# Selective-scan kernel on eight cores: B chosen by an fp32 matmul, C's rows broadcast by DMA out of the projection in SBUF, silu from ScalarE's table

### What is the reference?

```python
xc = silu(depthwise_conv3x3(ln(h) @ in_proj_w) + conv_b)   # and z, the gate
x_dbl = jnp.einsum('bkdl,kcd->bkcl', xs, x_proj_w)         # the projection
dts, Bs, Cs = x_dbl[:, :, :R], x_dbl[:, :, R:R+N], x_dbl[:, :, R+N:]
delta = jax.nn.softplus(dts @ dt_w + dt_b)
def step(h, inp):                                          # over the 64 positions
    u_l, d_l, B_l, C_l = inp
    dA = jnp.exp(d_l[..., None] * A)
    h = h * dA + (d_l * u_l)[..., None] * B_l[:, :, None, :]
    y = jnp.einsum('bkdn,bkn->bkd', h, C_l)
    return (h, y)
# y of the four directions is added, normalised, times silu(z), projected, added to the image
```

### What was edited?

- C: the bank, its bf16 matmul on TensorE and its copy on ScalarE are gone. For each step SyncE issues two DMAs; each takes one row of the projection (one partition of SBUF, 2 KB) and writes it to 64 partitions of `c_all`, 128 KB each. `c_all` has 4 slots where it had 3, and a slot is loaded again once the step that used it has been weighted.
- B: a fp32 matmul on the 32 rows of the direction, out of the projection in SBUF (`proj`), takes the place of the bf16 matmul on 96 rows.
- The three bf16 parts of the projection are gone: one copy and one subtraction less on ScalarE and VectorE, one subtraction less on GpSimd, and the 12 small DMAs of a chunk that arranged them.
- silu is one table function of ScalarE, written straight to its place, with a table load ahead of it and one behind it; the products on GpSimd (six of a chunk) are gone.
- SyncE's other transfers are placed between the steps by the same table as the other engines' work, and the projection stands one step earlier.

The diff, cut to its core:

```diff
-CRING = 3
+CRING = 4
...
         ("dt", 4): (8,), ("post", 1): (9,), ("prep", CONV_B): (11, 12, 13), ("dt", 5): (15,),
-        ("prep", RANK): (18,), ("prep", PROJ): (19,), ("dt", 0): (20,), ("dt", 1): (22,),
+        ("prep", RANK): (17,), ("prep", PROJ): (18,), ("dt", 0): (20,), ("dt", 1): (22,),
...
-        ("prep", RANK): (18,), ("prep", PROJ): (19, 20), ("dt", 0): (21,), ("dt", 1): (23,),
+        ("prep", RANK): (17,), ("prep", PROJ): (19,), ("dt", 0): (21,), ("dt", 1): (23,),
...
-        ("dt", 0): (None,), ("dt", 1): (None,), ("post", 0): (6,), ("post", 1): (10,), ("prep", PROJ): (19,),
+        ("dt", 0): (None,), ("dt", 1): (None,), ("post", 0): (6,), ("post", 1): (10,),
...
-        ("dt", 2): (1, 1, 2, 3), ("prep", CONV_A): (5, 5), ("dt", 3): (6, 6, 7, 8), ("dt", 4): (9, 9, 10, 11),
-        ("post", 1): (12, 13), ("prep", CONV_B): (15, 15), ("dt", 5): (16, 16, 17, 18),
-        ("prep", PROJ): (21,), ("dt", 0): (22, 22, 23, 24), ("dt", 1): (24, 24, 25, 26), ("prep", GATE_A): (27,),
-        ("prep", GATE_B): (28,), ("prep", VAR): (30,),
+        ("dt", 2): (1, 1, 2, 3), ("dt", 3): (6, 6, 7, 8), ("dt", 4): (9, 9, 10, 11), ("post", 1): (12, 13),
+        ("dt", 5): (16, 16, 17, 18), ("dt", 0): (22, 22, 23, 24), ("dt", 1): (24, 24, 25, 26), ("prep", VAR): (30,),
+    },
+    "sync": {
+        ("late", 0): (3,), ("prep", MEAN): (4,), ("dt", 2): (7,), ("dt", 3): (12,), ("dt", 4): (15,), ("dt", 5): (22,),
+        ("dt", 0): (28,), ("dt", 1): (30,),
     },
...
-            return c_bank if c == 0 and n in (CONV_B, RANK) else work
+            return spare if c == 0 and n in (CONV_B, RANK) else work
...
-            def copy_rows(c, directions):
-
-                sp.wait_ge(prep_pool, at(c, PP, POOL_LOW))
-                sp.sem_inc(unit_seen, 1)
-                for k in directions:
-                    if c:
-                        sp.wait_ge(c_ready, at(c - 1, NS, NPAIRS * (k + 1)))
-                    for part in range(3):
-                        sp.dma_start(rows[32 * part:32 * part + 32, k, :],
-                                     parts[32 * k:32 * k + 32, part, :]).then_inc(rows_copied[k], 16)
+            def load_c(c, s):
+
+                k, n = STEPS[s]
+                slot, turn = at(c, NS, s) % CRING, at(c, NS, s) // CRING
+                if turn:
+                    sp.wait_ge(weighted, at(c, NS, s - CRING + 1))
+                if s == 0:
+                    sp.wait_ge(prep_act, at(c, PA, ACT_PROJ))
+                for half in range(2):
+                    row = 32 * k + N + half * NPAIRS + n
+                    sp.dma_start(c_all[half * DB:(half + 1) * DB, slot, :],
+                                 proj[row:row + 1, c % 2, :].rearrange("p (o t) -> p o t", o=1).broadcast_to([1, DB, T])).then_inc(c_loaded[slot], 16)
...
@@ -347,28 +340,24 @@
             sp.dma_start(d["act"].rearrange("n c t -> c n t"), acted).then_inc(acted_out, 16)
             sp.wait_ge(acted_out, 16)
             load_post(0)
-            load_prep(1)
-            sp.wait_ge(field_cleared, 16)
-            copy_rows(0, (0,))
-            copy_unit(0, 0)
-            copy_unit(0, 1)
-            copy_rows(0, (1, 2, 3))
-            load_prep(2)
-            for c in range(chunks):
-                for v in range(2, NV):
-                    copy_unit(c, v)
-                if c + 1 < chunks:
-                    copy_rows(c + 1, (0, 1))
-                    copy_unit(c + 1, 0)
-                    copy_rows(c + 1, (2,))
-                    copy_unit(c + 1, 1)
-                if c + 3 < chunks:
-                    load_prep(c + 3)
-                if c:
-                    store(c - 1)
-                    load_post(c)
-                if c + 1 < chunks:
-                    copy_rows(c + 1, (3,))
+
+            def main(c, s):
+                if s is not None:
+                    load_c(c, s)
+
...
-                if s or c:
-                    pe.wait_ge(c_copied, at(c, NS, s))
-                pe.matmul(c_bank[:, :], sel_b[:, NPAIRS + n, :], rows[:, k, :], start=True, stop=True).then_inc(c_ready, 1)
...
                 k, n = STEPS[s]
                 if s or c:
                     pe.wait_ge(driven, at(c, NS, s))
-                if n == 0:
-                    pe.wait_ge(rows_copied[k], at(c, ROWS, ROWS))
-                pe.matmul(b_bank[:, :], sel_b[:, n, :], rows[:, k, :], start=True, stop=True).then_inc(b_ready, 1)
+                if s == 0:
+                    pe.wait_ge(prep_act, at(c, PA, ACT_PROJ))
+                ranks = slice(32 * k, 32 * k + 32)
+                pe.matmul(b_bank[:, :], sel[ranks, n, :], proj[ranks, c % 2, :], start=True, stop=True).then_inc(b_ready, 1)
...
-                copy_c(c, s)
...
-            def copy_c(c, s):
-                if s >= CRING or c:
-                    act.wait_ge(weighted, at(c, NS, s - CRING + 1))
-                act.wait_ge(c_ready, at(c, NS, s + 1))
-                act.activation(c_all[:, at(c, NS, s) % CRING, :], c_bank[:, :], ACT.Copy).then_inc(c_copied, 1)
-
             def silu(c, i):
 
                 t, m = i % 2, DB if i == 3 else DA
                 n = (CONV_A, CONV_B, GATE_A, GATE_B)[i]
                 bank = bank_of(c, n)
                 act.wait_ge(prep_full, at(c, USES, n + 1))
-                if i >= 2:
-                    act.wait_ge(prep_pool, at(c, PP, pool_conv(i - 2)))
-                elif i == 0 and c:
-                    act.wait_ge(prep_pool, at(c - 1, PP, POOL_GATES))
-                elif i == 1 and c >= 2:
-                    act.wait_ge(post_full, at(c - 2, 3, 2))
-                act.activation(pre[0:m, t, :], bank[0:m, :], ACT.Copy).then_inc(prep_act, 1)
-                act.activation(sig[0:m, t, :], bank[0:m, :], ACT.Exp, scale=-1.0).then_inc(prep_act, 1)
-                act.wait_ge(prep_act, at(c, PA, act_silu(i) - 2))
-                act.activation(sig[0:m, t, :], sig[0:m, t, :], ACT.Ln, bias=1.0).then_inc(prep_act, 1)
-                act.wait_ge(prep_act, at(c, PA, act_silu(i) - 1))
-                act.activation(sig[0:m, t, :], sig[0:m, t, :], ACT.Exp, scale=-1.0).then_inc(prep_act, 1)
+                if c >= 2:
+                    act.wait_ge(*((dt_pool, at(c - 2, NV * DT_POOL, NV * DT_POOL)) if i < 2 else
+                                  (post_pool, at(c - 2, GATED, GATED))))
+                act.preload_act_table_set("silu_and_others")
+                if i < 2:
+                    by_rows, by_cols = (slice(0, DB), slice(DB, 128)) if t else (slice(0, 128), slice(0, 128))
+                    act.activation(xs[by_rows, c % 2, 2 * t, :], bank[by_rows, :], ACT.Silu).then_inc(prep_act, 1)
+                    act.activation(xs[by_cols, c % 2, 1 + t, :].rearrange("p (w j i) -> p w i j", w=NP, j=PS),
+                                   bank[by_cols, :].rearrange("p (w i j) -> p w i j", w=NP, i=PS), ACT.Silu).then_inc(prep_act, 1)
+                else:
+                    act.activation(gate[0:m, c % 2, t, :], bank[0:m, :], ACT.Silu).then_inc(prep_act, 1)
+                act.preload_act_table_set("natural_log_exp_and_others")
...
-                elif n == PROJ and part == 0:
+                elif n == PROJ:
                     act.wait_ge(prep_full, at(c, USES, PROJ + 1))
-                    if c:
-                        for k in range(K):
-                            act.wait_ge(rows_copied[k], at(c - 1, ROWS, ROWS))
-                    act.activation(parts[:, 0, :], work[:, :], ACT.Copy).then_inc(prep_act, 1)
-                elif n == PROJ:
-                    act.wait_ge(prep_dve, at(c, PD, DVE_REST))
-                    act.activation(parts[:, 1, :], rest[:, :], ACT.Copy).then_inc(prep_act, 1)
+                    if c >= 2:
+                        act.wait_ge(b_ready, at(c - 2, NS, NS))
+                        act.wait_ge(weighted, at(c - 2, NS, NS))
+                    act.activation(proj[:, c % 2, :], work[:, :], ACT.Copy).then_inc(prep_act, 1)
...
-                else:
...
-                    dve.tensor_tensor(rest[:, :], work[:, :], parts[:, 0, :], ALU.subtract).then_inc(prep_dve, 1)
...
                 pool.wait_ge(scanned, at(c, NS, s + 1))
-                pool.wait_ge(c_copied, at(c, NS, s + 1))
+                pool.wait_ge(c_loaded[at(c, NS, s) % CRING], 32 * (at(c, NS, s) // CRING + 1))
                 r = hs[:, at(c, NS, s) % STATES, :, :]
                 pool.tensor_tensor(r, r, c_all[:, at(c, NS, s) % CRING, :].rearrange("p (o t) -> p o t", o=1).broadcast_to(
                     [128, TILES, T]), ALU.mult).then_inc(weighted, 1)
...
-                elif what == "prep" and n in (GATE_A, GATE_B):
-                    t, m = n - GATE_A, (DA, DB)[n - GATE_A]
-                    pool.wait_ge(prep_act, at(c, PA, act_silu(2 + t)))
-                    if c >= 2:
-                        pool.wait_ge(post_pool, at(c - 2, GATED, GATED))
-                    pool.tensor_tensor(gate[0:m, c % 2, t, :], pre[0:m, t, :], sig[0:m, t, :], ALU.mult).then_inc(prep_pool, 1)
```

(168 more changed lines are left out.)

### What did one profiled run look like?

How to read it: one execution, slowest core, us unless ns; L and a number is a source line. 1 busy time by engine, 2 the same in 40 slices (tenths; PEclk the granted TensorE clock), 3 DMA queues, 4 the chain that set the end, 5 groups by cost and what they waited for, 6 DMA issues and landing times. The chain is left out here.

```text
span 1623.5 us, 12406 instructions; the slowest of 8 cores (1615.9 to 1623.5 us)
## 1 busy us (share of the span) xinstructions
PE 1218.7 (75%) x3330; PEld 327.2 (20%) x3330; DVE 1416.4 (87%) x1266; ACT 1006.0 (62%) x1703; POOL 1267.0 (78%) x573
## 2 busy tenths in 40 slices
PE   4677778877877787877877788778877676662986
PEld 1122112211221121211221122112211111110432
DVE  2199999999999999999999999999999999934374
ACT  3476667666566757675766666667676665422583
POOL 3289998989799989988898888998989888631352
PEclk9678768886888678877987788877886876765997
DMA  5212121212112212121121212121212121002000
GB/s 143 57 36 52 31 55 34 52 26 59 35 33 48 46 28 52 26 59 39 29 49 31 67 27 52 32 55 34 52 26 59 34 41 38 1 5 56 1 1 20
DMA packets 28544, 65.72 MB, mean 40 GB/s; under 512 B 7701, under 2 KB 12153, under 8 KB 28346
## 3 DMA queue, kind: packets, MB, share of 16 engines
q1 hardware_dynamic: 28474, 64.93, 17.5%
HBM read 8.81 MB, written 2.55 MB: 7 GB/s over the span
## 5 line engine op out<-in xcount | busy, mean ns | idle before, releaser
L852 POOL TENSOR_TENSOR hs<-hs,c_all 128x1536 f32<-128x1536 f32 x256 | 882.7, 3448 | 160.3 <-DVE hs L761 142.3
L761 DVE TENSOR_TENSOR_SCAN hs<-decay,drive 128x1024 f32<-128x1024 f32 (+1 forms) x512 | 866.6, 1731 | 0.8 <-ACT decay L579 0.8
L579 ACT ACTIVATE decay<-dd,a_neg 128x504 f32<-128x504 f32 x768 | 491.9, 703 | 309.4 <-DVE hs L761 309.0
L748 DVE TENSOR_TENSOR drive<-dd,b_bank 128x1024 f32<-128x1024 f32 (+1 forms) x512 | 461.0, 944 | 16.5 <-PE b_bank L411 16.0
L425 PE MATMUL y_a<-hs,fold 128*64 128x512 f32 x1024 | 356.2, 782 | 4.3 <-POOL hs L852 3.9
L411 PE MATMUL b_bank<-rows,sel_b 96*128 96x512 bf16 x256 | 119.4, 467 | 233.7 <-DVE drive L748 231.2
L425 PE MATMUL y_b<-hs,fold 128*64 128x512 f32 x512 | 186.1, 816 | 0.0
L394 PE MATMUL c_bank<-rows,sel_b 96*128 96x512 bf16 x256 | 117.7, 460 | 68.3 <-ACT c_all L586 65.5
L586 ACT ACTIVATE c_all<-c_bank 128x512 f32<-128x512 f32 x256 | 147.6, 576 | 16.8 <-PE c_bank L394 16.6
L466 PE MATMUL work<-pad,w_tap 97*128 97x512 f32 x270 | 155.2, 722 | 2.9 <-POOL pad L861 2.9
L411 PEld LDWEIGHTS b_bank<-rows,sel_b 96*128 96x128 bf16 x256 | 25.3, 99 | 525.8 <-DVE drive L748 452.9
(11 more groups left out here) (182 smaller groups left out, 1121.5 us busy)
## 6 DMA issues: line engine op xcount, KB each, us to landing
dd<-stage SPq DMA_DIRECT2D x192, 256.0 KB, 4.4
rows<-parts SPq DMA_DIRECT2D x96, 32.0 KB, 1.9
image<-in_x SPq DMA_DIRECT2D x4, 384.0 KB, 7.4
act_scratch<-hs SPq DMA_DIRECT2D x1, 1536.0 KB, 7.9
hact<-act_scratch SPq DMA_DIRECT2D x8, 192.0 KB, 2.6
hprep<-act_scratch SPq DMA_DIRECT2D x7, 192.0 KB, 2.4
strips<-field_scratch SPq DMA_DIRECT2D x4, 286.0 KB, 5.3
tokens_out<-tok_out SPq DMA_DIRECT2D x4, 192.0 KB, 2.2
```

The lines of the kernel that those rows point to most:

```text
L579: i = act.activation(dst[:, :, lo:hi], src[:, :, lo:hi], ACT.Exp, scale=a_neg[:, k, t, n:n + 1])
L748: dve.tensor_tensor(drive[:, tiles, :], dd[:, place_no(c, k) % PLACES, tiles, 1, :], b_bank[:, :].rearrange("p (o t) -> p o t", o=1).broad ...
L761: dve.tensor_tensor_scan(dst, dec, drv, 0.0, ALU.mult, ALU.add).then_inc(scan_done, 1)
L852: pool.tensor_tensor(r, r, c_all[:, at(c, NS, s) % CRING, :].rearrange("p (o t) -> p o t", o=1).broadcast_to([128, TILES, T]), ALU.mult).t ...
```

### How fast was the old version?

| | us |
|---|---|
| median of 3 runs | 1626.13 (1625.76 to 1629.17) |
| the profiled execution | 1625.25 |
| span of its slowest core | 1623.5 |
| busy VectorE / GpSimd / TensorE / ScalarE | 1416.4 / 1267.0 / 1218.7 / 1006.0 |
| ahead of the first step; the 256 steps; behind them | 0 to 81; 81 to 1430; 1430 to 1624 |

### Did it help?

Run time went up by 10.6%.

The kernel after takes 1800.59 us (1795.93 to 1803.1, 4 runs), the kernel before 1627.65 us in the same comparison: a ratio of 1.1056, with a 95% interval of 1.1023 to 1.1089. It is 173 us slower.

What follows compares the result with a forecast made beforehand. The prediction took the single-partition broadcasts in the DMA queue to bound the steps, holding up GpSimd and through it VectorE: 66 + 256 x 6.4 + 250 (copies of `dd`) + 194 = 2150 us, range 1605 to 2950 us.

Steps and rivals of the forecast that it cites:

- the two broadcasts of a step were counted one behind the other: In the DMA queue: 256 KB a step, out of two single partitions, one after the other, 6.4 us a step.
- The 3.2 us: Time of one 128 KB broadcast: 0.4 us for 16 KB, from landings of 2.1 and 1.7 us, times 8.
- The test that was set for the broadcasts: To keep up with VectorE's 5.19 us a step, a broadcast of 128 KB must take no more than 2.6 us.
- Its figure for the kernel on that footing: Whole kernel by the skill page's 27.2 GB/s port: 4.8 us a broadcast, some 2900 us.
- VectorE bounds the kernel before: In the 256 steps: VectorE's scans and drives take 1327.6 us, 5.19 us a step, in a stage of 1349 us.
- the source of the broadcasts decides: In the steps: new traffic decides, 256 KB a step out of two single partitions; slots hide latency, not rate.
- The other side: Rival for the broadcasts: 128 KB in 0.7 us at the copies' rate, DMA hidden, kernel 1608 us; faster 0.24.
- The price of the copies behind the broadcasts: In the same queue: 192 copies of `dd`, about 1.3 us each at 193 GB/s, 250 us.
- the prediction's own sum: Whole kernel: 66 + 256 x 6.4 + 250 + 194 = 2150 us.
- The path to VectorE: In the steps: GpSimd waits for C, and through its states VectorE waits; no separate size given.
- B's fp32 matmul costs nothing: On TensorE in each step: 2 x 0.71 = 1.4 us, fits under the scans, counted as 0.
- The gain of about 15 us: At the start and on VectorE: shorter start and one subtraction less a chunk, about 15 us gained, an estimate.

### Why was the prediction right about the direction and wrong about the size?

The main cause of the measured outcome is this: each broadcast reads one partition of SBUF 64 times, and such a source moves only 26 to 29 GB/s. The two reads of a step come from different groups of partitions and run side by side at 58 GB/s, so the 256 KB of a step take 4.6 us. The same queue must bring 6 MB of `dd` a chunk, another 1.2 us a step. That makes 5.8 us a step, where VectorE needs 5.2 us. With the same number of transfers and bytes out of 64 partitions, or out of one row of device memory, the kernel took 1684 us; with all but the first eight broadcasts left out, 1681 us; with both rows of a step out of one group of four partitions, 2840 us. The kernel after takes 1800.59 us, so 117 to 120 of its 173 us of loss go when the slow source goes. What stays then, 54 to 57 us, is due to B's fp32 matmul: it costs 82 us there, less 28 us that the rest of the change gains. But with the slow broadcasts in place, B in bf16 gave back 5 us at most.

- The step that failed is that the two broadcasts of a step were counted one behind the other. The prediction took 3.2 us for each and added them up to 6.4 us a step, 1638 us over 256 steps. In the trace after, one takes SyncE 2.29 us by the median, 4.57 us a step, 1170 us: they run side by side, 58 GB/s together. With the two rows in one group of four partitions they did go one behind the other, at 26 GB/s and 4.84 us each.
- The 3.2 us were wrong too, the other way. They came from the difference of two landings, 2.1 us for 16 KB into one partition and 1.7 us for 0.8 KB. A difference of 0.4 us between two transfers that are nearly all latency doesn't carry a rate that is then multiplied by 4096 (8 in a broadcast, 512 broadcasts); it was also a write into one partition, while the case was a read. The runs show 4.84 us for 128 KB out of one path. The two errors work against each other, and that is luck: 4.84 us one behind the other would have given 9.7 us a step and over 2970 us, and 3.2 us side by side would have given 3.2 us a step, 4.2 us with the copies as they were counted, which hides under the 5.2 us of VectorE. The prediction came out at 2150 us, 350 us too high.
- The test that was set for the broadcasts, no more than 2.6 us each to keep up with VectorE, was one that they pass, at 2.29 us. By that test alone the kernel would not be slower. It is the copies of `dd` in the same queue that bring a step to 5.8 us. The sum had a term for them, and that is why the direction came out right; the test left them out.
- The Trainium skill, page "SBUF — State Buffer", section "Door 1: The DMA port swizzle", puts four neighbouring partitions on one port of 27.2 GB/s. By that rule, the trace agrees: with both rows in one group of four, a stretch of only broadcasts moved 26 GB/s and each took 4.84 us, where the prediction worked out 4.8 us from the page. By the same rule two rows 8 partitions apart lie on two ports, and these moved 58 GB/s together; the prediction put them one behind the other at that price as well. Its figure for the kernel on that footing, some 2900 us, is also added up wrongly: 66 + 512 x 4.8 + 250 + 194 is 2968 us. The kernel with neighbouring rows took 2840 us.
- That VectorE bounds the kernel before, and that what leaves ScalarE and GpSimd is off its path, agrees with the traces: ScalarE's busy time fell from 1006.0 to 920.7 us and GpSimd's from 1267.0 to 1197.2 us, and the kernel got slower. No run took this part of the change alone.
- That the source of the broadcasts decides, and not their latency or their bytes, was right: out of 64 partitions the same bytes landed in 2.3 us and not in 8.9 us. The other side, the rate of the copies of `dd`, would have given 1608 us. Even with transfers at such a rate the kernel took 1684 us, because of B's matmul.
- The price of the copies behind the broadcasts was too low: 1.3 us each was counted, and an issue took 1.65 us, 317 us in place of 250 us. With the measured 4.57 us a step and these 317 us the prediction's own sum gives 66 + 1170 + 317 + 194 = 1747 us, some 53 us under the measured time. Of these, 14 us are the start (the first drive came at 80.4 us, and 66 us were counted), 28 us are the steps beyond these issues (1516 against 1488 us), 3 us lie behind the steps, and 7 us are the difference between the median and the span of the profiled run.
- The path to VectorE was named only in part. The prediction had GpSimd late with C and VectorE held up through the states. GpSimd does wait 212.5 us for C, but VectorE's longest waits, 92.9 us in 17 stops, are for copies of `dd`, which stand in the same queue behind the broadcasts. No run gave these copies a queue of their own, so how much of the loss hangs on their place behind the broadcasts is open.
- That B's fp32 matmul costs nothing was wrong, though its own time was forecast well: 1.4 us, and 1.43 to 1.48 us a step were measured, where the two bf16 matmuls of before took 0.93 us together. It doesn't fit under the scans everywhere. With the broadcasts out of the way, VectorE waits 75.2 us for B's bank, and B in bf16 took the kernel from 1680.67 to 1598.78 us, 82 us. With the slow broadcasts in place it took it from 1800.59 to 1795.22 us only, which is within the spread of the runs. The reverse holds too: with B in bf16, the broadcasts cost 196 us (1795.22 against 1598.78 us), and 120 us with B in fp32.
- The gain of about 15 us from the start and from VectorE's lost subtraction could not be seen in the result. The first drive came at 80.4 us, and at 81.3 us before. Without the broadcasts and with B in bf16 the kernel is 28 us faster than before (1598.78 against 1626.62 us). No run takes this gain apart. The traces suggest that most of it is TensorE's relief: VectorE's waits for TensorE in the steps fell from 35 to 16 us, the lost subtraction was 0.66 us a chunk, 5 us in all, and the first drive came 1 us earlier.

### What carries over to other kernels?

Price a broadcast by its source: how many separate partitions of SBUF does it read, do those that are on the way together lie in different groups, and how much does each have to give in the time that there is? Read out of device memory, a row that many partitions need cost this kernel no more than a copy out of 64 partitions (1684.29 against 1683.83 us); out of one partition it moved at about an eighth of a copy's rate. Test a queue by everything that it carries in a step, and not by the new transfers alone. When two resources are late in one stage, take each away alone and both together: the shorter wait shows its price (82 us here) only once the longer is gone (5 us or less while it is there).

### What did the runs show of the hardware?

- Broadcasts that read SBUF partitions of one group of four move 26 GB/s, at a DMA share of 0.89. The busy share alone doesn't tell a slow source from real traffic: 16 us of broadcasts at 0.88 moved 58 GB/s, 4 us of mostly copies at 1.02 moved 223 GB/s.
- Two such reads, 8 partitions apart, overlap: 2.29 us for 128 KB where two neighbours took 4.84 us. They do so although one queue issues them one after the other.
- The same 64-fold read of one 2 KB row out of device memory landed in 3.0 us, while device memory was read at 47 GB/s over the whole span. Out of one partition of SBUF it was 8.9 us, most of it behind earlier transfers of the same queue.
- A fp32 matmul on 32 rows costs 1.43 us a step and one in bf16 0.47 us (365.1 and 120.6 us over 256 steps), at mean granted clocks of 0.77 and 0.75 in the slowest cores.
